# Layer 0's row sums turned by VectorE and GpSimd in all rows, and x1 shared from the second row behind

**Profiler page.** One profiled execution on the slowest core, in us unless ns is written; L12 is line 12 of the kernel. 1 busy time (PEld: TensorE's weight loads), 2 busy tenths in 40 slices (PEclk: granted clock), 3 DMA queues, 4 the chain that ended last, 5 costly groups with the idle time before them and its releaser, 6 DMA issues.

```text
span 1454.3 us, 16488 instructions
## 1 busy us (share of the span) xinstructions
PE 1444.4 (99%) x6530; PEld 1200.0 (83%) x6530; DVE 1047.8 (72%) x761; ACT 889.6 (61%) x725; POOL 83.2 (6%) x135
## 2 busy tenths in 40 slices
PE   9999999999999999999999999999999999999998
PEld 8878888888888888888888888888888888888886
DVE  6898787676574755646464656445988989998998
ACT  7777666556464454535354535335778778777876
POOL 0000000000000000002030303010000000000000
PEclk9999999999999999999999999999999999999999
DMA  9899997787685766757575757567999999999990
GB/s 355 291 354 357 340 376 298 276 341 292 251 331 206 296 241 258 263 207 273 204 285 207 276 195 295 188 255 302 422 420 407 390 395 388 393 403 392 386 379 34
DMA packets 65596, 444.40 MB, mean 306 GB/s; under 512 B 7728, under 2 KB 8368, under 8 KB 13552
## 3 DMA queue, kind: packets, MB, share of 16 engines
q1 hardware_dynamic: 61488, 431.32, 77.6%
q0 software_dynamic: 3600, 11.80, 2.2%
q10 hardware_dynamic: 432, 0.23, 0.1%
HBM read 435.19 MB, written 8.13 MB: 305 GB/s over the span
## 4 chain that ended last, share of the span: by engine, by line
PE 98%; DVE 1%; ACT 1%; DMA 0%; issue 0%; ACTq 0%; DVEq 0%
PE acc L788 25%; PE acc L769 25%; PE acc L770 25%; PE h_ps L788 7%; PE h_ps L769 7%; PE h_ps L770 7%; PE h_ps L693 2%; PE turned L710 1%; DVE adj_lo L621 0%; PE turned L705 0%; DMA w_sb<-w_nodes 0%; ACT adj_hi L463 0%; PE acc L728 0%; ACT L457 0%; PE acc L736 0%
## 5 line engine op out<-in xcount | busy, mean ns | idle before, releaser
L621 DVE TENSOR_TENSOR adj_lo<-ring,adj_hi 128x2048 fp32r<-128x2048 f32 x303 | 693.9, 2291 | 354.7 <-ACT adj_hi L463 353.7
L463 ACT CAST adj_hi<-ring 128x2048 fp32r<-128x2048 f32 x303 | 580.3, 1915 | 472.8 <-PE h_ps L770 274.0
L769 PE MATMUL acc<-adj_hi,h 128*128 128x512 f32 x1020 | 398.2, 390 | 0.2 <-ACT adj_hi L463 0.2
L770 PE MATMUL acc<-adj_hi,h 128*128 128x512 f32 x1020 | 397.2, 389 | 0.0
L788 PE MATMUL acc<-adj_lo,h 128*128 128x512 f32 x1020 | 273.3, 390 | 0.4 <-DVE adj_lo L621 0.4
L621 DVE TENSOR_TENSOR adj_lo<-late_ring,adj_hi 128x2048 fp32r<-128x2048 f32 x103 | 235.8, 2289 | 32.3 <-ACT adj_hi L463 31.5
L769 PE MATMUL acc<-adj_hi,x_hi 128*128 128x512 f32 x604 | 236.5, 392 | 0.0
L463 ACT CAST adj_hi<-late_ring 128x2048 fp32r<-128x2048 f32 x103 | 197.3, 1916 | 63.5 <-PE acc L770 50.3
L770 PE MATMUL acc<-adj_hi,x_lo 128*128 128x512 f32 x604 | 235.1, 389 | 0.0
L788 PEld LDWEIGHTS acc<-adj_lo,h 128*128 128x128 f32 x1020 | 191.0, 188 | 41.8 <-DVE adj_lo L621 2.2
L769 PEld LDWEIGHTS acc<-adj_hi,h 128*128 128x128 f32 x1020 | 191.5, 188 | 39.8 <-ACT adj_hi L463 0.6
(11 more groups left out here) (92 smaller groups left out, 506.7 us busy)
## 6 DMA issues: line engine op xcount, KB each, us to landing
ring<-adj_tiles SPq DMA_DIRECT2D x303, 1024.0 KB, 6.0
late_ring<-adj_tiles SPq DMA_DIRECT2D x103, 1024.0 KB, 7.8
x_cols<-xT SPq DMA_DIRECT2D x16, 256.0 KB, 7.5
partials<-stage POOLq DMA_DIRECT2D x15, 256.0 KB, 3.9
partial_in<-partials POOLq DMA_DIRECT2D x15, 256.0 KB, 7.0
out<-stage POOLq DMA_DIRECT2D x15, 256.0 KB, 6.5
ring<-adj_tiles SPq DMA_DIRECT2D x2, 512.0 KB, 7.3
setup<-lin_WT SPq DMA_DIRECT2D x1, 128.0 KB, 2.3
```

Of the source, the lines that this page charges most:

```text
L463: nc.scalar.copy(adj_hi[:, p % HI_BUFS, :], raw(slot)).then_inc(hi_made, 1)
L621: nc.vector.tensor_tensor(adj_lo[:, p % LO_BUFS, :], raw(PLACES[p][0]), adj_hi[:, p % HI_BUFS, :].bitcast(F32), ALU.subtract).then_inc(lo_ ...
L769: nc.tensor.matmul(bank_[:, :], feat_hi[:, chunk + k, :], hi, start=(first and k == 0), stop=False)
L770: done = nc.tensor.matmul(bank_[:, :], feat_lo[:, chunk + k, :], hi, start=False, stop=(p == LAST_JOB and k == TILE_CHUNKS - 1))
```

**Old kernel.**

| what | before |
|---|---|
| median of 3 runs | 1455.38 us (1454.85 to 1460.02) |
| the profiled execution's own time | 1456.1 us |
| its span in the profile | 1454.3 us |
| TensorE matmuls (PE) | 1444.4 us busy, 99% |
| VectorE (DVE) | 1047.8 us, 72% |
| ScalarE (ACT) | 889.6 us, 61% |
| GpSimd (POOL) | 83.2 us, 6% |
| DMA | 444.40 MB, mean 306 GB/s |
| chain that ended last | PE 98%, DVE 1%, ACT 1% |

**Reference program.**

```python
# layer 0
h = x @ neigh_W.T
deg = adj.sum(axis=1, keepdims=True) + 1.0
h = adj @ h / deg
x = layernorm(x + concat([x, h], -1) @ lin_W.T)          # this is x1
# layer 1
agg = relu((adj @ x) @ W_agg)
s = sigmoid(w)[:, None]
x = layernorm(x + s * agg + (1.0 - s) * x)
```

**Modification.** All 16 rows of layer 0 are turned by VectorE's square transposes and GpSimd's copies. ScalarE's copy of the sums and the TensorE transposes of layer 0 are gone. The steps of a row's end are placed later, with a list of their own for row 15 ("last"). A row's x1 is used for layer 1's sums by rows from the second behind it (before: from the first behind it), and at most 11 tiles of a row are shared (before: 10). With that, 0+0+1+...+11+11+11+11 = 99 tiles are shared where 105 were.

```diff
 FIRST_SHARING = 1
-MOST_SHARED = 10
+FIRST_PARTIAL = 2
+MOST_SHARED = 11
...
 def shared(b):
-    return min(b, MOST_SHARED)
+    return max(0, min(b - 1, MOST_SHARED))
...
 ACT_STEPS = {
-    0: {2: "sums", 3: "partial", 4: "scale", 9: "std", 12: "x1 hi"},
+    0: {3: "partial", 9: "scale", 14: "std", 19: "x1 hi"},
+    "last": {3: "partial", 8: "scale", 11: "std", 14: "x1 hi"},
     1: {5: "relu a", 6: "relu b", 10: "std", 11: "norm a", 12: "norm b"},
 }
 DVE_STEPS = {
-    0: {3: "inverse", 5: "y", 6: "stats a", 7: "stats b", 9: "rstd", 10: "norm a", 11: "norm b", 12: "x1 lo"},
+    0: {2: "squares", 8: "inverse", 10: "y", 12: "stats a", 13: "stats b", 15: "rstd", 16: "norm a", 17: "norm b",
+        20: "x1 lo"},
+    "last": {2: "squares", 7: "inverse", 9: "y", 10: "stats a", 11: "stats b", 12: "rstd", 13: "norm a", 14: "norm b",
+             15: "x1 lo"},
     1: {2: "add", 3: "x1", 6: "y", 7: "stats a", 8: "stats b", 9: "vare", 10: "rstd"},
 }
-PE_STEPS = {0: {1: "turn"}, 1: {2: "turn"}, "moved": {}}
-
-MOVED_ROWS = range(10, BLOCKS - 1)
+PE_STEPS = {0: {}, "last": {}, 1: {2: "turn"}}
+TAIL = 13
+
+
+def kind(r):
+
+    return "last" if r == BLOCKS - 1 else ROWS[r][0]
...
 SQUARE = 32
 SQUARES = P // SQUARE
-ACT_STEPS["moved"] = {3: "partial", 10: "scale", 14: "std", 17: "x1 hi"}
-DVE_STEPS["moved"] = {5: "squares", 9: "inverse", 11: "y", 12: "stats a", 13: "stats b", 14: "rstd", 15: "norm a",
-                      16: "norm b", 17: "x1 lo"}
-
-
-def kind(r):
-    return "moved" if r in MOVED_ROWS else ROWS[r][0]
-
-
-def turned_before(r):
-
-    return sum(1 for q in range(r) if q not in MOVED_ROWS)
-
-
-def moved_before(r):
-    return sum(1 for q in range(r) if q in MOVED_ROWS)
-
-TAIL = 13
...
-            for n in range(BLOCKS - FIRST_SHARING):
-                pool.wait_ge(partial_copied, n + 1)
-                pool.dma_start(partials[n, :, :], stage_flat).then_inc(partial_stored, 16)
-                r = n + FIRST_SHARING
-                if r in MOVED_ROWS:
-
-                    pool.wait_ge(squares_made, moved_before(r + 1))
-                    pool.wait_ge(part_made, r)
-                    squares = sumT[:, :].rearrange("p (s n) -> p s n", s=SUBS)
-                    for feats in range(SQUARES):
-                        fr = slice(feats * SQUARE, (feats + 1) * SQUARE)
-                        for some in range(SQUARES):
-                            nr = slice(some * SQUARE, (some + 1) * SQUARE)
-                            done = nc.gpsimd.tensor_copy(moved_v[nr, :, fr], squares[fr, :, nr])
-                    done.then_inc(squares_moved, 1)
-            pool.wait_ge(partial_stored, 16 * (BLOCKS - FIRST_SHARING))
+            for b in range(BLOCKS):
+
+                if b:
+                    pool.wait_ge(part_made, b)
+                pool.wait_ge(squares_made, b + 1)
+                for feats in range(SQUARES):
+                    fr = slice(feats * SQUARE, (feats + 1) * SQUARE)
+                    for some in range(SQUARES):
+                        nr = slice(some * SQUARE, (some + 1) * SQUARE)
+                        done = nc.gpsimd.tensor_copy(moved[nr, :, fr], squares[fr, :, nr])
+                done.then_inc(squares_moved, 1)
+                if b >= FIRST_PARTIAL:
+                    n = b - FIRST_PARTIAL
+                    pool.wait_ge(partial_copied, n + 1)
+                    pool.dma_start(partials[n, :, :], stage_flat).then_inc(partial_stored, 16)
+            pool.wait_ge(partial_stored, 16 * (BLOCKS - FIRST_PARTIAL))
             for i, b in enumerate(LAYER1_ROWS):
                 if shared(b):
 
                     pool.wait_ge(sum_added, i)
-                    if i == 1:
-                        pool.wait_ge(part_made, BLOCKS - 1)
-                    pool.dma_start(partial_in[:, :], partials[b - FIRST_SHARING, :, :]).then_inc(partial_loaded, 16)
+                    pool.wait_ge(part_made, BLOCKS)
+                    pool.dma_start(partial_in[:, :], partials[b - FIRST_PARTIAL, :, :]).then_inc(partial_loaded, 16)
...
-                if step == "sums":
+                if step == "partial" and shared(b):
                     act.wait_ge(tile_used, ROW_END[r])
-                    if r:
-                        act.wait_ge(turned_made, turned_before(r))
-                    if r - 1 in MOVED_ROWS:
-                        act.wait_ge(squares_moved, moved_before(r))
-                    nc.scalar.copy(sumT[:, :], acc[r % 2][:, :]).then_inc(sum_copied, 1)
-                elif step == "partial" and shared(b):
-                    act.wait_ge(tile_used, ROW_END[r])
-                    if b > FIRST_SHARING:
-                        act.wait_ge(partial_stored, 16 * (b - FIRST_SHARING))
+                    if b > FIRST_PARTIAL:
+                        act.wait_ge(partial_stored, 16 * (b - FIRST_PARTIAL))
                     nc.scalar.copy(stage_flat, acc_partial[b % 2]).then_inc(partial_copied, 1)
                 elif step == "scale":
                     act.wait_ge(inv_made, b + 1)
                     if r:
                         act.wait_ge(y_made, r)
                     for s in range(SUBS):
-                        sums = moved_v if r in MOVED_ROWS else turned_v
-                        done = nc.scalar.activation(part[:, s, 0:LAST], sums[:, s, 0:LAST], ACT.Copy,
+                        done = nc.scalar.activation(part[:, s, 0:LAST], moved[:, s, 0:LAST], ACT.Copy,
...
                 if step == "squares":
                     dve.wait_ge(tile_used, ROW_END[r])
 
-                    dve.wait_ge(turned_made, turned_before(r))
-                    dve.wait_ge(squares_moved, moved_before(r))
+                    if r:
+                        dve.wait_ge(squares_moved, r)
                     nc.vector.transpose(sumT[:, :], acc[r % 2][:, :]).then_inc(squares_made, 1)
                 elif step == "inverse":
-                    if r in MOVED_ROWS:
-                        dve.wait_ge(squares_moved, moved_before(r + 1))
-                    else:
-                        dve.wait_ge(turned_made, turned_before(r + 1))
+                    dve.wait_ge(squares_moved, r + 1)
                     if r:
                         dve.wait_ge(part_made, r)
-                    nc.vector.tensor_scalar(deg1[:, :], (moved_v if r in MOVED_ROWS else turned_v)[:, :, LAST], 1.0, None, ALU.add).then_inc(deg_made, 1)
+                    nc.vector.tensor_scalar(deg1[:, :], moved[:, :, LAST], 1.0, None, ALU.add).then_inc(deg_made, 1)
                     dve.wait_ge(deg_made, b + 1)
                     nc.vector.reciprocal(inv_deg[:, :], deg1[:, :]).then_inc(inv_made, 1)
...
             def turn(r):
-                layer, b, _ = ROWS[r]
-                if r:
+                if r > BLOCKS:
                     pe.wait_ge(y_made, r)
-                if layer == 0:
-                    pe.wait_ge(ident_made, 1)
-                    pe.wait_ge(sum_copied, turned_before(b + 1))
-                    for s in range(SUBS):
-                        done = nc.tensor.transpose(turned_v[:, s, :], sumT[:, s * P:(s + 1) * P], ident[:, :])
-                else:
-                    pe.wait_ge(agg_w_in, 16)
-                    pe.wait_ge(sum_added, r - BLOCKS + 1)
-                    for s in range(SUBS):
-                        done = nc.tensor.matmul(turned_v[:, s, :], sumT[:, s * P:(s + 1) * P], agg_w[:, :],
-                                                start=True, stop=True)
+                pe.wait_ge(agg_w_in, 16)
+                pe.wait_ge(sum_added, r - BLOCKS + 1)
+                for s in range(SUBS):
+                    done = nc.tensor.matmul(turned_v[:, s, :], sumT[:, s * P:(s + 1) * P], agg_w[:, :],
+                                            start=True, stop=True)
                 done.then_inc(turned_made, 1)
...
-                        if r - 2 in MOVED_ROWS:
-                            pe.wait_ge(squares_made, moved_before(r - 1))
-                        elif r - 2 < BLOCKS:
-                            pe.wait_ge(sum_copied, turned_before(r - 1))
+                        if r - 2 < BLOCKS:
+                            pe.wait_ge(squares_made, r - 1)
...
-                        if tile == 0 and b == FIRST_SHARING:
+                        if tile == 0 and b == FIRST_PARTIAL:
                             pe.wait_ge(h_lo_made, TILES)
                             pe.wait_ge(resid_made, TILES)
-                        if tile == 0 and b > FIRST_SHARING + 1:
-                            pe.wait_ge(partial_copied, b - FIRST_SHARING - 1)
+                        if tile == 0 and b > FIRST_PARTIAL + 1:
+                            pe.wait_ge(partial_copied, b - FIRST_PARTIAL - 1)
```

More of the change, by code:

```diff
@@ L203, in graph_two_layers @@
         acc_partial = [h_ps[:, 1, 2 * n:2 * n + 2, :, :].rearrange("p c w f -> p (c w f)") for n in range(2)]
-        moved_v = partial_in[:, :].rearrange("p (s f) -> p s f", s=SUBS)
+        moved = partial_in[:, :].rearrange("p (s f) -> p s f", s=SUBS)
```

(19 more changed lines are left out.)

**Predicted.** The prediction took TensorE to bound the kernel nearly everywhere. From 1455.4 us it took 4.9 us for eleven turns and added 2.0 us of waits (1.5 behind row 15, 0.5 in layer 1): 1452.5 us, between 1448.5 and 1459.

**After the run.** The edit cost 0.81% of the run time.

| what | before | after |
|---|---|---|
| median | 1455.64 us (6 runs, 1454.85 to 1460.02) | 1468.34 us (6 runs, 1467.35 to 1469.12) |
| ratio after / before | | 1.0081, 95% interval 1.0068 to 1.0094 |
| span in the profile | 1454.3 us | 1465.3 us |
| VectorE busy | 1047.8 us | 1070.8 us |
| GpSimd busy | 83.2 us | 280.9 us |

The account below looks back on a forecast made before the run.

Parts of the forecast that it names:

- TensorE bounds the kernel: Nearly everywhere: TensorE is busy 99% of the span, so only changes to its own work or its waits count.
- The changed sharing is neutral: Layers 0 and 1: six tiles fewer shared cost six more loads, casts and splits on engines with room, no matmul.
- Eleven turns leave TensorE and give back 4.9 us: Layer 0 row ends: TensorE no longer turns 11 rows, at 0.44 us a turn, saving 4.9 us.
- GpSimd's 16 copies take 11.5 us a row: Between squares and degree: copies mostly fit in six jobs, 16.4 us, or five behind the last row, 13.6 us.
- A loss of 1.5 us behind row 15: "x1 hi" shares a step with "norm b", so ScalarE's next cast waits for a split; TensorE waits about 1.5 us.
- 0.5 us for closer steps in layer 1: Layer 1's pairs of a 5-job and a 16-job row press VectorE's steps closer, perhaps costing 0.5 us.
- The way to a slower kernel: Short layer 1 and early rows: VectorE's split about 1 us late in a dozen rows, 1463 us; slower over 0.5%: 0.11.

**Why the prediction was wrong.**

The prediction was 1452.5 us (1448.5 to 1459); measured were 1468.34 us, 12.7 us over the kernel before. The main cause: GpSimd's sixteen copies of a row and VectorE's subtraction do not run side by side. A copy that meets a subtraction takes about 2.35 us and not 0.29 us, so behind rows 0 to 10 the copies took 17.5 to 18.0 us from the first start to the last end, where six jobs of TensorE last 16.4 us. VectorE waited 1.2 to 2.2 us at the degree step in each of these rows and 2.8 us behind row 15; its next `adj_lo` came late, and in the rows with few shared tiles and behind row 15 TensorE stood. With the degree step of rows 0 to 14 moved two jobs back, and the steps behind it two or three, the kernel took 1461.13 us, 7.2 us less; with layer 0's subtractions cut in halves and no step moved, 1459.88 us, 8.5 us less. A second, smaller cause, read from the trace: two of ScalarE's steps behind row 15 stand in the same job as the VectorE step whose result they need, and cost 4.1 us.

- **TensorE bounds the kernel, so only its own work and its waits count.** Right. TensorE's losses account for the difference: the trace shows 42 matmuls fewer up to 550 us than with the later degree step (9.6 us, from one execution of each), and 6.6 us lost behind row 15.
- **The changed sharing is neutral.** Right: the kernel before with the sharing alone changed took 1456.17 us, beside 1456.4 us without, ratio 1.0004 (0.9995 to 1.0014).
- **Eleven turns leave TensorE and give back 4.9 us.** It fits the sum: -4.9 + 9.6 + 6.6 = 11.3 us, against 12.7 measured and 11.0 between the two profiled spans, but no run took the turns away with nothing else changed. With both losses mended (the later degree step, and row 15 turned by TensorE as before) the kernel was 0.16% faster than before, 2.3 us of the 4.4 that ten turns should give; the rest was not found.
- **"GpSimd's 16 copies take 11.5 us a row", against six jobs, 16.4 us.** This is the step that failed: behind rows 2 to 10 the sixteen copies took 17.3 us added up, and 17.95 us from the first start to the last end. The 11.5 us were a mean over rows 10 to 14 of the kernel before, and held only for what VectorE did beside those copies. Each copy is short (0.29 us) or as long as the subtraction that it meets, and the sum goes by how many are met. A job with a shared tile keeps TensorE busy 5.44 us with one subtraction of 2.29 us, any other job 2.72 us with one too. In the kernel before, the copies behind rows 10 to 13 met four subtractions and took 12.5 to 12.9 us; those behind row 14, among shared jobs only, met one and took 6.7 us. The change started them three jobs earlier in the row, where fewer jobs are shared ones: behind row 10, with the same shared jobs following as before, they met six and took 17.3 us instead of 12.5. The same holds in the early rows, which have few shared tiles or none. That two kinds of copy stood behind the mean of 719 ns could be seen: in the kernel before the fastest took 281 ns, the median 291, the slowest 2446. The line that the prediction used carried only the mean; and the line of VectorE's wait, "up to 1.5 us", already said that four jobs were too few even there.
- **A loss of 1.5 us behind row 15, from "x1 hi" in the same step as "norm b".** ScalarE makes x1's rounded half in the job in which VectorE finishes x1, so its next cast waits. The mechanism was right and this stall measured 2.15 us, but it was one of three. The second was the degree step, five jobs (13.6 us) behind VectorE's transposes, with the copies 15.6 us long from first to last: 2.5 us. The third was of the very kind that was named and was overlooked in the same list: ScalarE's "std" stands in the same step as VectorE's "stats b", so ScalarE waited 3.8 us and its next cast was late: 1.95 us lost for TensorE. With row 15 alone turned by TensorE as before, the kernel took 1461.91 us, 6.4 us less.
- **0.5 us for closer steps in layer 1.** Not seen: from 1110 to 1400 us TensorE starts 1325 matmuls, before 1324.
- **The way to a slower kernel, VectorE falling a microsecond behind in a dozen rows.** The count fits (12 waits), but by luck, as the cause given, VectorE's closer steps and added transposes, was not the one at work: VectorE's busy time rose by only 23 us in 1465 and it had time to spare; it waited for another engine. The prediction gave all ways to a loss of over 0.5% a chance of 0.11; 0.81% was measured.

The sixteen copies behind one row, of the kernel before (rows 10 and 14) and of the changed kernel (rows 10 and 14; busy us, mean ns):

```profile
L341 POOL COPY partial_in<-sumT 32x128 f32<-32x128 f32 x16 | 12.5, 784 | 7.8 <-DVE sumT L533 7.1
L341 POOL COPY partial_in<-sumT 32x128 f32<-32x128 f32 x16 | 6.7, 416 | 13.5 <-DVE sumT L533 12.9
```

```profile
L331 POOL COPY partial_in<-sumT 32x128 f32<-32x128 f32 x16 | 17.3, 1082 | 50.2 <-DVE sumT L518 49.6
L331 POOL COPY partial_in<-sumT 32x128 f32<-32x128 f32 x16 | 6.5, 409 | 57.7 <-DVE sumT L518 57.1
```

The three stalls behind row 15 can be read in the timeline of TensorE, from the starts of the groups of four `adj_lo` matmuls, of the changed kernel:

```profile
1028.47 1.07 PE L764 MATMUL acc<-adj_lo,x_hi 128*128 128x512 f32 x4
...
1032.97 1.19 PE L764 MATMUL acc<-adj_lo,x_hi 128*128 128x512 f32 x4 [1.62 <-DVE adj_lo L606]
...
1041.87 1.07 PE L764 MATMUL acc<-adj_lo,x_hi 128*128 128x512 f32 x4
...
1046.41 1.19 PE L764 MATMUL acc<-adj_lo,x_hi 128*128 128x512 f32 x4 [0.16 <-DVE adj_lo L606]
...
1051.98 1.07 PE L764 MATMUL acc<-adj_lo,x_hi 128*128 128x512 f32 x4
...
1056.68 1.21 PE L764 MATMUL acc<-adj_lo,x_hi 128*128 128x512 f32 x4 [0.17 <-DVE adj_lo L606]
```

One group follows the other after 2.72 us when nothing waits. Here the distances are 4.50, 4.54 and 4.70 us, 1.8 to 2.0 us too long; shorter delays behind each make up the rest of the 6.6 us. The first is the degree step, the second `std`, the third x1's rounded half. What VectorE and ScalarE did at these places, in the same timeline:

```profile
1030.34 0.17 DVE L523 TENSOR_SCALAR deg<-partial_in 128x4 f32<-128x4 f32 x1 [2.82 <-POOL partial_in L331]
...
1041.93 0.30 ACT L405 ACTIVATE std<-stats,eps 128x4 f32<-128x4 f32 x1 [3.76 <-DVE stats L557]
...
1051.88 0.62 ACT L411 CAST x_hi<-y 128x512 fp32r<-128x512 f32 x1 [3.50 <-DVE y L575]
```

**What to carry to other kernels.**

A mean duration of a GpSimd instruction holds only for the load on VectorE under which it was measured: look at its minimum and maximum, and at what VectorE runs beside it, before the same work is moved to a busier stretch. An engine off the critical path needs its result asked for late enough; two jobs more of distance, at no cost in work, were worth 7.2 us here, because VectorE, while it waited, made its next tile late. In a list of steps, a step of one engine that needs the other engine's step of the same job stops both: look for all such pairs, not for one.

**What the runs showed of the hardware.**

A GpSimd copy of 32x128 float32 within SBUF took 0.28 to 0.29 us with VectorE idle and up to 2.44 us beside a VectorE subtraction of 2.29 us with both inputs in SBUF; with subtractions of half the columns the longest copy of the row that was compared took 1.23 us. The subtractions themselves paid little: 2293 ns on average, 2291 before; a smaller one, of 128x512, took 765 ns on average, 686 before. The Trainium skill, "SBUF — State Buffer", section "Who interferes with whom", says that a VectorE instruction with two SBUF inputs contends with a GpSimd instruction that reads SBUF, and it calls contention on the ports that the two engines share an exclusive lock. These traces agree: a caught copy lasts to about the subtraction's end, 0.16 us after it in the pair at 87 us (the copy ended at 89.54 us, the subtraction at 89.38 us), and cutting the subtraction in halves halved the longest copy. So the time of the copies has to be worked out from VectorE's schedule.
